# An attention and expert kernel with its row scatters placed elsewhere, long products of TensorE moved between short ones, and filler products in TensorE's waits

## Chip, cores and metric

The kernel runs on one core of a Trainium2 chip. The metric is the device time of one execution in microseconds.

## Reference

A block of two halves: a linear attention with two decaying states for each head, and a layer of 8 experts with capacity. There are 2 x 1024 tokens of width 128, all float32.

```python
h = _layernorm(x) * (1 + ca) + sa
x = x + ga * _L0_attn_ref(h, Wq, Wk, Wv, Wbeta, bbeta, Wo, bo, ln_gamma, ln_beta)
h = _layernorm(x) * (1 + cb) + sb
x = x + gb * _L0_ffn_ref(h, router_w, w1, w2)

# attention, 16 heads of 8, two states (c) a head, for each token t
M = M * b_t[:, :, None, None] + (k_t[:, :, None] * v_t[:, None, :])[:, None]
Z = Z * b_t[:, :, None] + k_t[:, None, :]
y = einsum('bd,bcde->be', q_t, M) / (einsum('bd,bcd->b', q_t, Z) + EPS)

# experts: two of eight for each token, 641 slots for each expert
logits = xf @ router_w.T
k_probs, k_idx = top_k(softmax(logits), 2)
rank = ...                      # how many pairs chose this expert before
buf = zeros((E, capacity, H)).at[flat_e, slot].add(dispatched)
h = silu(einsum('ech,ehf->ecf', buf, w1))
out_buf = einsum('ecf,efh->ech', h, w2)
combined = sum(out_buf[flat_e, slot] * keep * k_probs)
```

## The kernel before

The 2,048 tokens go through the attention in four groups of four tiles of 128 tokens. The decay is computed in blocks of 32 tokens, so TensorE (`pe`) runs very many short products: 128 of 32x32 by 9 columns in each `attention(g, t)`, 64 of 32x32 by 128 in each `scores(g, t)`. Each engine runs its own list of steps, and semaphores join them; `pe_body(g)` mixes the rest of group g with the projections and transposes of g + 1 and g + 2 (n and m). After a group's attention come its projection, second norm, the choice of experts and the slot of each token; then GpSimd (`pool`) writes the rows to their slots in DRAM with 8 indirect DMAs for each group (`dispatch`), the last group's in two halves. When all rows are out, the experts' slots are read back, and the eight experts follow (from about 246 us on). The bank `T6` holds the output of attention, `T4` and `T5` the transposes, banks 0 to 3 the scores.

Of the kernel before, what the change touches and what calls it, by code (L numbers as in the profile page):

```python
# [13 lines left out]
P = 128  # L14
# [14 lines left out]
TG = 4  # L29
# [125 lines left out]
def program(nc, x_d, wall_d, wo_d, rows_d, rwt_d, w1_d, w2_d, ct_d, wmod_d, const_d, bo_d, out_d):  # L155
# [14 lines left out]
    with ctx:  # L170
# [168 lines left out]
        T6 = ps[:, 6, :]  # L339
        T7 = ps[:, 7, :]  # L340
        O_ps = ps[:, 6, 0:H * E1]
        Z_ps = ps[:, 6, 256:256 + TG * HC]
        T7_top = ps[:, 7, 256:512]
        U_ps = ps[:, 7, 0:2 * BPT * PW].rearrange("p (a j w) -> p a j w", a=2, w=PW)

# [250 lines left out]
        def _(pool):  # L596
# [45 lines left out]

            pool.wait_ge(s_const, 16)
            keys_decayed(0)
            for g in range(GROUPS - 1):
                if g:
                    dispatch(whole(g - 1), 0, TG)
                else:
                    residual_bias(0)

                pool.wait_ge(u_ps.sem, u_ps.now(g))
                keys_decayed(g + 1)
                residual_bias(g + 1)

            dispatch(whole(GROUPS - 2), 0, TG)
            dispatch(half_a, half_a.lo, half_a.hi)
            dispatch(half_b, half_b.lo, half_b.hi)
# [40 lines left out]
        def _(act):  # L698
# [147 lines left out]
            def act_body(g, more):  # L846
                n = g + 1

                m = g + 2
                if more:  # L850
                    projections(n)
                    values(n)
                    block_values(n, 0, 2)
                    feature_exp(n)
                    query_factors(n)
                    block_factors(n)
                copy_scores(g, 2)
                if more:
                    key_factors(n)
                copy_scores(g, 3)  # L860
                if more:
                    query_factors_T(n)
                    keys_T(n)
                    block_values(n, 2, BPT)
                    if m < GROUPS:
                        normalised(m)
                    output_T(whole(g))
                    queries_T(n)
                    act.wait_ge(o_ps.sem, o_ps.now(g))
                    kept_input(n)  # L870
                    inv_std(whole(g), 0)
                    copy_scores(n, 0)
                    copy_scores(n, 1)
                    inv_std(whole(g), 1)
                    second_input(whole(g))
                    if m < GROUPS:
                        layer_input(m)
                    pair_rows(whole(g))
                    gap(whole(g))
                    if m < GROUPS:  # L880
                        softplus(m)
                else:
                    output_T(half_a)
                    inv_std(half_a, 0)
                    inv_std(half_a, 1)
                    second_input(half_a)
                    output_T(half_b)
                    pair_rows(half_a)
                    gap(half_a)
                    inv_std(half_b, 0)  # L890
                    inv_std(half_b, 1)
                    second_input(half_b)
                    pair_rows(half_b)
                    gap(half_b)
# [42 lines left out]
        def _(dve):  # L937
# [44 lines left out]
            def rope_products(g, lo=0, hi=TG):  # L982

                dve.wait_ge(raw_done.sem, raw_done.now(g, hi))
                uv = raw[:, lo:hi, 0:2 * DM].rearrange("p t (h r d) -> p t h r d", r=2, d=ROPE_HALF)
                for n, (m_, r, name) in enumerate(((m1, 0, "cos"), (m2, 1, "sin"), (m3, 0, "sin"), (m4, 1, "cos"))):
                    v_.tensor_tensor(m_[:, lo:hi], uv[:, :, :, r, :], rope_table(name, g, lo, hi), ALU.mult).then_inc(rope_a.sem, hi - lo)  # L987
                    if n == 0 and hi == TG:
                        block_rates(g)

            def block_rates(g):
# [208 lines left out]
            def dve_body(g, more):  # L1200
                n, m = g + 1, g + 2
                if g == 0:
                    gate_tables()
                if more:
                    rope_products(n, 0, TG // 2)
                normed(g, 0)
                if more:
                    rope_products(n, TG // 2, TG)
                    rotated(n)
                states(g, 2)  # L1210
                if more:
                    features(n)
                gated(g, 2)
                mask_states(g, 2)
                normed(g, 1)
                states(g, 3)
                mask_states(g, 3)
                gated(g, 3)
                if more:
                    queries_T(n)  # L1220
                    normed(g, 2)
                    decayed_queries(n)
                    factors_T(n)

                    dve.wait_ge(st_done.sem, st_done.now(g))
                    v_.tensor_scalar(state[:, 0], state[:, 0], K["keep"][:, bass.ds(n, 1)], None, ALU.mult).then_inc(carry_done.sem, 1)
                    normed(g, 3)
                    own_norm(whole(g))
                    gated(n, 0)
                    states(n, 0)  # L1230
                    second_statistics(whole(g))
                    mask_states(n, 0)
                    gated(n, 1)
                    states(n, 1)
                    second_norm(whole(g))
                    mask_states(n, 1)
                    choice(whole(g))
                    if m < GROUPS:
                        clipped_logits(m)
                    slot(whole(g))  # L1240
                    weights(whole(g))
                    counted(whole(g))
                else:
                    own_norm(half_a)
                    normed(g, 2)
                    second_statistics(half_a)
                    second_norm(half_a)
                    normed(g, 3)
                    choice(half_a)
                    own_norm(half_b)  # L1250
                    second_statistics(half_b)
                    second_norm(half_b)
                    slot(half_a)
                    counted(half_a)
                    weights(half_a)
                    choice(half_b)
                    slot(half_b)
                    weights(half_b)
# [185 lines left out]
        def _(pe):  # L1444
# [13 lines left out]
            def tr(out, in_, **kw):  # L1458
                return nc.tensor.transpose(out, in_, ident[0:in_.shape[0], 0:in_.shape[0]])  # L1459

            def norm_T(g):

                for t in range(TG):
# [16 lines left out]
            def project(g, lo, hi):  # L1480

                for t in range(lo, hi):
                    if t >= 2:
                        pe.wait_ge(raw_done.sem, raw_done.now(g, t - 1))
                    elif t and g == 0:
                        pe.wait_ge(zclamp.sem, zclamp.now(g))
                    elif t and g >= 2:
                        pe.wait_ge(row_done.sem, row_done.now(g - 2))
# [180 lines left out]
            def pe_body(g, more):  # L1669
                n, m = g + 1, g + 2  # L1670
                if more:
                    project(n, 1, TG)
                    exponents(n)
                adds(g, 2)
                scores(g, 2)
                attention(g, 1)
                adds(g, 3)
                scores(g, 3)
                if more:
# [6 lines left out]
                    decayed_query_T(n)  # L1686
                    out_project(whole(g))
                    scores(n, 0)
                    adds(n, 0)

                    pe.wait_ge(qiT_done.sem, qiT_done.now(n))
                    scores(n, 1)
                    adds(n, 1)
                    attention(n, 0)
                    second_T(whole(g))
                    if m < GROUPS:
                        norm_T(m)
                    route(whole(g))
                    if m < GROUPS:
                        logit_bias(m)  # L1700
                        decay_logits(m)
                        project(m, 0, 1)
                    ranks(whole(g))
                else:

                    pe.wait_ge(row_done.sem, row_done.before(g))
                    input_back(half_a)
                    output_T(half_a)
                    out_project(half_a)
                    attention(g, 2)  # L1710
                    attention(g, 3)
                    second_T(half_a)
                    input_back(half_b)
# [1 line left out]
                    route(half_a)  # L1715
                    out_project(half_b)
                    ranks(half_a)
                    second_T(half_b)
                    route(half_b)
                    ranks(half_b)  # L1720

            norm_T(0)
            pe.wait_ge(s_biasrow, 1)
# [11 lines left out]
                    f = mm(ps[:, 2, (2 * b + n) * DM:(2 * b + n + 1) * DM], c_rep[:, b, :], wmod[:, j * DM:(j + 1) * DM], start=True, stop=True)  # L1735
            f.then_inc(s_modb, 1)
            pe.wait_ge(s_small, 32)
            query_T(0)
            key_T(0, (T6, T7))
            pe.wait_ge(s_gate, 2)  # L1740
            pe.wait_ge(qx_done.sem, qx_done.now(0))
            pe.wait_ge(fqx_done.sem, fqx_done.now(0))
            pe.wait_ge(kT_done.sem, kT_done.now(0))
# [4 lines left out]
            scores(0, 1)  # L1748
            adds(0, 1)
            attention(0, 0)  # L1750
            norm_T(1)
            logit_bias(1)
            decay_logits(1)
# [114 lines left out]
```

## Time and profile before

| | us |
|---|---|
| median of 3 runs | 352.57 (351.59 to 354.25) |
| the profiled execution | 350.65, its span 348.8 |
| PE busy | 259.6 (74%) |
| DVE busy | 203.2 (58%) |
| ACT busy | 122.9 (35%) |
| POOL busy | 96.7 (28%) |
| mean granted TensorE clock | 0.738 of full speed |

PE is TensorE, PEld its weight loads, DVE VectorE, ACT ScalarE, POOL GpSimd. "Issue" is idle time for which the profile shows no awaited engine. A granted clock of 1.00 is 2.4 GHz, one of 0.50 is 1.2 GHz. L1552 is line 1552 of the kernel before; helpers such as the transpose (L1459) have one line for all their uses. L1594 and L1599 are `scores`, L1552 and L1559 `attention`, L1489 `project`, L617 the scatters.

### The profile page before, as it was taken

What the parts mean: (1) busy time and instruction counts of PE and PEld (TensorE: products, weight loads), DVE (VectorE), ACT (ScalarE), POOL (GpSimd) and SP (SyncE); (2) the same over time, 40 slices, a digit from 0 to 9 for tenths busy, and PEclk for the clock granted to TensorE, in tenths of its full rate; (3) what the DMA queues carried; (4) which work ended last, traced back from release to release, by engine and by line L of the source; (5) the groups of instructions that cost most, each with busy time, mean ns of one, the idle gap of its engine ahead of it and who ended that gap; (6) DMA issues with size and microseconds to landing.
All of it is one profiled execution on the core that took longest, in us unless ns stands there. A gap on an engine that the chain in (4) does not pass through costs nothing.

```text
span 348.8 us, 10938 instructions
## 1 busy us (share of the span) xinstructions
PE 259.6 (74%) x4578; PEld 203.6 (58%) x4578; DVE 203.2 (58%) x782; ACT 122.9 (35%) x274; POOL 96.7 (28%) x106
## 2 busy tenths in 40 slices
PE   4858788879979979969966457520689999999900
PEld 3556556757537757537855346410488888888800
DVE  5277798776556586638495425470665434344584
ACT  3357546642443643435432002230123333322300
POOL 0020014000274000354000620035035445554581
PEclk9985769685585685676685555555599999999965
DMA  6994000000010000010000100001312443521365
GB/s 212 344 393 201 5 0 7 4 4 2 9 48 11 4 4 3 16 49 4 4 5 2 36 29 5 2 15 47 113 54 87 120 124 92 165 83 39 134 226 160
DMA packets 18051, 24.95 MB, mean 72 GB/s; under 512 B 2663, under 2 KB 11256, under 8 KB 18002
## 3 DMA queue, kind: packets, MB, share of 16 engines
q1 hardware_dynamic: 15634, 20.02, 17.5%
q0 software_dynamic: 2368, 4.24, 3.8%
q8 instruction: 36, 0.59, 0.7%
q14 instruction: 13, 0.11, 0.1%
HBM read 12.62 MB, written 12.15 MB: 71 GB/s over the span
## 4 chain that ended last, share of the span: by engine, by line
PE 52%; DVE 13%; issue 13%; DMA 3%; ACT 2%; POOL 2%; SPq 0%; DVEq 0%; POOLq 0%
PE ps L1459 8%; PE ps L1552 8%; PE ps L1802 7%; PE ps L1785 7%; PE ps L1594 6%; PE ps L1489 3%; PE ps L1559 2%; PE ps L1579 2%; PE ps L1649 2%; DVE last_p L1386 2%; DVE arena L1021 2%; PE ps L1599 1%; POOL dispatched L617 1%; DMA arena<-pair_out 1%; PE ps L1627 1%
## 5 line engine op out<-in xcount | busy, mean ns | idle before, releaser
L617 POOL DMA_INDIRECT dispatched<-row,idx x32 | 33.1, 1033 | 129.9 <-DVE row L1163 88.9
L664 POOL DMA_INDIRECT pair_out<-arena,meta x40 | 39.6, 991 | 51.0 <-DVE arena L1377 36.8
L933 ACT ACTIVATE arena<-ps 128x385 f32<-128x385 f32 (+1 forms) x64 | 27.6, 439 | 68.5 <-PE ps L1785 57.8
L1552 PE MATMUL ps<-v,wts 32*32 32x9 f32 x2048 | 32.0, 190 | 17.3 <-issue 16.3
L1802 PE MATMUL ps<-w2t,arena 128*128 128x128 f32 x320 | 42.6, 281 | 2.4 <-DVE arena L1377 2.2
L1802 PEld LDWEIGHTS ps<-w2t,arena 128*128 128x128 f32 x320 | 39.9, 191 | 4.8 <-DVE arena L1377 3.6
L1552 PEld LDWEIGHTS ps<-v,wts 32*32 32x32 f32 x2048 | 29.3, 136 | 22.4 <-issue 22.2
L1785 PE MATMUL ps<-arena,w1t 128*128 128x256 f32 (+1 forms) x128 | 39.1, 447 | 1.1 <-issue 1.1
L1459 PE MATMUL ps<-const,arena 128*128 128x128 f32 x120 | 24.1, 349 | 16.3 <-DMA arena<-dispatched 12.4
L1785 PEld LDWEIGHTS ps<-arena,w1t 128*128 128x128 f32 x128 | 23.7, 197 | 11.3 <-issue 2.8
L1459 PEld LDWEIGHTS ps<-const,arena 128*128 128x128 f32 x120 | 19.0, 184 | 18.4 <-DMA arena<-dispatched 12.5
L816 ACT COPY s_sb<-ps 128x512 f32<-128x512 f32 x16 | 9.4, 585 | 48.8 <-PE ps L1594 42.0
L1377 DVE TENSOR_SCALAR arena<-ps,meta 128x128 f32<-128x128 f32 x35 | 11.6, 349 | 21.6 <-PE ps L1802 12.8
L1048 DVE SCALAR_TENSOR_TENSOR arena<-arena,dec,ps 128x18 f32<-128x18 f32 x128 | 19.7, 230 | 7.6 <-remote 7.3
L640 POOL TENSOR_TENSOR arena<-arena,ex 128x256 f32<-128x256 f32 x16 | 10.5, 686 | 41.4 <-ACT ex L769 23.0
L1489 PE MATMUL ps<-wall,hT 128*128 128x384 f32 x32 | 21.9, 852 | 0.0
L1594 PE MATMUL ps<-arena,fkT 32*32 32x128 f32 x512 | 17.4, 343 | 2.6 <-issue 2.3
L1594 PE MATMUL ps<-arena,kT 32*32 32x128 f32 x512 | 14.4, 332 | 4.6 <-issue 4.4
L1070 DVE SCALAR_TENSOR_TENSOR wts<-s_sb,ps 128x512 f32<-128x512 f32 x16 | 11.0, 686 | 11.1 <-ACT s_sb L816 8.1
L987 DVE TENSOR_TENSOR arena<-arena,const 128x256 f32<-128x256 f32 x32 | 12.9, 455 | 4.3 <-ACT arena L743 4.2
L1594 PEld LDWEIGHTS ps<-arena,fkT 32*32 32x32 f32 x512 | 10.8, 117 | 6.3 <-issue 4.8
L1489 PEld LDWEIGHTS ps<-wall,hT 128*128 128x128 f32 x32 | 9.6, 324 | 6.4 <-ACT arena L743 3.2
(188 smaller groups left out, 450.1 us busy)
## 6 DMA issues: line engine op xcount, KB each, us to landing
dispatched<-fill SPq DMA_DIRECT2D x12, 260.0 KB, 4.8
pair_out<-zero SPq DMA_DIRECT2D x6, 512.0 KB, 6.9
arena<-dispatched SPq DMA_DIRECT2D x8, 325.0 KB
w1t<-in_w SPq DMA_DIRECT2D x8, 256.0 KB
w2t<-in_w SPq DMA_DIRECT2D x8, 256.0 KB
arena<-pair_out SPq DMA_DIRECT2D x4, 512.0 KB
arena<-pair_out SPq DMA_DIRECT2D x4, 256.0 KB, 3.1
out<-arena SPq DMA_DIRECT2D x4, 256.0 KB, 3.0
```

What stands on the lines that cost most here:

```text
L617: pool.indirect_dma_start(disp_d, bass.IndirectOffsetOnAxis(ap=idx[:, p.g, t, k:k + 1], axis=0), row[:, p.g, t, k, :], None, bounds_check= ...
L664: pool.indirect_dma_start(pair_d, bass.IndirectOffsetOnAxis(ap=meta[:, u, a, 0:1].bitcast(U32), axis=0), orow[:, u, a, :], None, bounds_ch ...
L933: a_.activation(hid[:, u, f, c0:c0 + cn], ps[:, k % 4, 0:cn], ACT.Silu).then_inc(hid_done[u].sem, 1)
L987: v_.tensor_tensor(m_[:, lo:hi], uv[:, :, :, r, :], rope_table(name, g, lo, hi), ALU.mult).then_inc(rope_a.sem, hi - lo)
L1048: v_.scalar_tensor_tensor(state[:, (n + 1) % NB, a, :], state[:, n, a, :], dec[:, g % 2, at:at + 1], U_ps[:, a, j, :], ALU.mult, ALU.add). ...
L1377: v_.tensor_scalar(orow[:, u, a, :], row_bank(u, a)[:, 0:P], meta[:, u, a, 1:2], None, ALU.mult).then_inc(r_done[u].sem, 1)
L1459: return nc.tensor.transpose(out, in_, ident[0:in_.shape[0], 0:in_.shape[0]])
L1489: mm(proj_bank(g, t)[:, 0:3 * DM], hT[:, t * P:(t + 1) * P], wall[:, 0:3 * DM], start=True, stop=True).then_inc(proj.sem, 1)
L1552: mm(O_ps[r, h * E1:(h + 1) * E1], wts[r, t % 2, h, :], v1[r, g % 2, t, h, :], start=(h == 0), stop=False, skip_group_check=True, tile_pos ...
L1594: f = mm(ps[j * BLK:(j + 1) * BLK, hg, at:at + P], st(r), mv_(r), skip_group_check=True, tile_position=(hg * 32, j * BLK), **kw)
L1785: mm(ps[:, k % 4, 0:cn], w1t[:, u, f * P:(f + 1) * P], bT[:, u, c0:c0 + cn], start=True, stop=True).then_inc(up_ps[u].sem, 1)
L1802: m = mm(row_bank(u, a)[:, 0:P], hid[:, u, f, 1 + a * P:1 + (a + 1) * P], w2t[:, u, f, :], start=(f == 0), stop=(f == FT - 1))
```

## The change

- GpSimd: the scatters of group g - 1 now come after the decayed keys and the residual of g + 1, and wait for the first attention product of that group; those of the last group but one wait for all attention of the last group.
- TensorE: `norm_T(m)` moves ahead of `adds(n, 0)`, `logit_bias(m)` and `decay_logits(m)` ahead of `adds(n, 1)`, `project(m, 0, 1)` ahead of `route`, `exponents(n)` behind `scores(g, 2)`. The logits go to bank 4, not bank 6.
- ScalarE and VectorE: `layer_input(m)`, `softplus(m)`, `clipped_logits(m)` and `block_rates(g)` are moved to suit.
- `keep_streaming(bank, n)` runs n products of bf16 constants, 512 columns each, whose result nobody reads, at many points of TensorE's list; some have a new wait before them.

```diff
@@ banks
-        Z_ps = ps[:, 6, 256:256 + TG * HC]
+        Z_ps = ps[:, 4, 0:TG * HC]
@@ gpsimd
             keys_decayed(0)
+            residual_bias(0)
             for g in range(GROUPS - 1):
-                if g:
-                    dispatch(whole(g - 1), 0, TG)
-                else:
-                    residual_bias(0)
-
                 pool.wait_ge(u_ps.sem, u_ps.now(g))
                 keys_decayed(g + 1)
                 residual_bias(g + 1)
-
+                if g:
+                    pool.wait_ge(att_ps.sem, att_ps.now(g + 1, 1))
+                    dispatch(whole(g - 1), 0, TG)
+
+            pool.wait_ge(att_ps.sem, att_ps.now(GROUPS - 1))
             dispatch(whole(GROUPS - 2), 0, TG)
@@ scalar, act_body
                     copy_scores(n, 0)
+                    if m < GROUPS:
+                        layer_input(m)
                     copy_scores(n, 1)
                     inv_std(whole(g), 1)
+                    if m < GROUPS:
+                        softplus(m)
                     second_input(whole(g))
-                    if m < GROUPS:
-                        layer_input(m)
                     pair_rows(whole(g))
                     gap(whole(g))
-                    if m < GROUPS:
-                        softplus(m)
@@ vector, rope_products
-                    if n == 0 and hi == TG:
+                    if n == 3 and hi == TG:
                         block_rates(g)
@@ vector, dve_body
                     gated(n, 1)
+                    if m < GROUPS:
+                        clipped_logits(m)
                     states(n, 1)
                     second_norm(whole(g))
                     mask_states(n, 1)
                     choice(whole(g))
-                    if m < GROUPS:
-                        clipped_logits(m)
@@ tensor
+            def keep_streaming(bank, n):
+
+                for _ in range(n):
+                    mm(bank.rearrange("p (n c) -> p n c", c=P), ident_b[:], later_b[:].unsqueeze(1).to_broadcast([P, 4, P]), start=True, stop=True)
+
@@ tensor, project
-                    elif t and g == 0:
+                    elif t and g < 2:
                         pe.wait_ge(zclamp.sem, zclamp.now(g))
@@ tensor, pe_body
                     project(n, 1, TG)
-                    exponents(n)
                 adds(g, 2)
                 scores(g, 2)
+                if more:
+                    exponents(n)
                 attention(g, 1)
@@ tensor, pe_body
                     scores(n, 0)
-                    adds(n, 0)
-
                     pe.wait_ge(qiT_done.sem, qiT_done.now(n))
-                    scores(n, 1)
-                    adds(n, 1)
-                    attention(n, 0)
-                    second_T(whole(g))
                     if m < GROUPS:
                         norm_T(m)
-                    route(whole(g))
+                    keep_streaming(T6, 3)
+                    adds(n, 0)
+                    keep_streaming(T6, 3)
+                    scores(n, 1)
                     if m < GROUPS:
                         logit_bias(m)
                         decay_logits(m)
+                    adds(n, 1)
+                    attention(n, 0)
+                    if m < GROUPS:
+                        pe.wait_ge(zclamp.sem, zclamp.now(m))
+                    keep_streaming(T4, 2)
+                    second_T(whole(g))
+                    if m < GROUPS:
                         project(m, 0, 1)
+                    pe.wait_ge(w_done.sem, w_done.now(n, 2))
+                    keep_streaming(ps[:, 0, :], 2)
+                    route(whole(g))
+                    if m == GROUPS:
+                        keep_streaming(ps[:, 0, :], 3)
                     ranks(whole(g))
                 else:
 
                     pe.wait_ge(row_done.sem, row_done.before(g))
                     input_back(half_a)
                     output_T(half_a)
+                    pe.wait_ge(y_done.sem, y_done.now(g, 2))
+                    keep_streaming(T6, 5)
                     out_project(half_a)
                     attention(g, 2)
+                    pe.wait_ge(w_done.sem, w_done.now(g))
+                    keep_streaming(ps[:, 0, :], 4)
                     attention(g, 3)
@@ tensor, pe_body
                     ranks(half_a)
+                    keep_streaming(ps[:, 0, :], 12)
                     second_T(half_b)
+                    keep_streaming(ps[:, 0, :], 3)
                     route(half_b)
+                    keep_streaming(ps[:, 0, :], 5)
                     ranks(half_b)
+                    keep_streaming(ps[:, 0, :], 34)
@@ tensor, first group
             pe.wait_ge(s_small, 32)
+            keep_streaming(ps[:, 3, :], 8)
             query_T(0)
             key_T(0, (T6, T7))
             pe.wait_ge(s_gate, 2)
+            keep_streaming(ps[:, 3, :], 5)
@@ tensor, first group
             attention(0, 0)
+            keep_streaming(T4, 8)
             norm_T(1)
```

## Rows read from the trace of the kernel before

**Rows 1.** Waits of PE, 20 to 232 us (total, times, longest us).

```profile
PE ps L1552 <- issue: 16.3, 19, 1.9
PE ps L1594 <- issue: 6.7, 12, 1.1
```

**Rows 2.** Timelines of POOL and of PE, 193 to 214 us (start us, us).

```profile
193.51 1.01 POOL L617 DMA_INDIRECT dispatched<-row,idx  x1 [29.28 <-DVE row L1163]
194.83 0.97 POOL L617 DMA_INDIRECT dispatched<-row,idx  x1 [0.30 <-issue]
...
203.63 0.29 PE L1552 MATMUL ps<-v,wts 32*32 32x9 f32 x5 [1.16 <-issue]
...
212.07 1.89 PE L1552 MATMUL ps<-v,wts 32*32 32x9 f32 x128
```

**Rows 3.** Windows (us, busy PE, PEld, DVE, ACT, POOL, PEclk, DMA share, GB/s).

```profile
90.00:95.00 5.00, 4.75 (x12) 1.96 (x10) 3.86 (x19) 1.82 (x5) 1.37 (x1) 0.53 0.01 2
...
221.00:233.00 12.00, 6.18 (x27) 4.71 (x27) 8.56 (x52) 4.24 (x14) 0.97 (x1) 0.50 0.01 1
```

## The prediction

> Up to 246 us the kernel follows TensorE's instruction stream, except in the joins with VectorE and in the last group. The chain of waits gives PE most of the path, and "issue" gaps, in which PE waits for nothing the profile shows, cost 16.3 us ahead of the attention's short products (L1552) and 6.7 us inside the scores (L1594) [rows 1]. The gaps stand where GpSimd scatters rows, eight to a group, one every 1.3 us [rows 2]. Under them the short products of one attention tile took from 193.7 to 206.2 us; those of the next tile took 1.89 us without them [rows 2]. The same befell scores from 98.2 to 105.9 and from 149.4 to 157.0 us, whose clean neighbours took about 1.5 us.
>
> The change starts each group's scatters after the next group's first attention product. There PE runs second transposes, routing and projections, few and long. From 93.5 to 95 us a scatter lies over projections, and PE is busy for 4.75 of the 5 us [rows 3]. Gaps removed: 6.1 + 6.1 + 10.7, about 23 us. Given back: the second set starts near the old 183.8 us, lasts 10.3 us and still reaches the scores and the next attention (3 us); a little under the transposes and joins with VectorE (2 us). The third set starts when the last attention ends and needs 10.3 us; the old distance from there to the first scatter of the last group is about 11 us (221 to 231.9), so it just fits. Net 18 us.
>
> The fillers use PE's idle time and keep its clock up. Today it is granted 0.50, which is 1.2 GHz, from 181 to 250 us and in parts of every group before [rows 3]. Long products would shorten, short ones hardly; but fillers also stand in the path, and VectorE is then near its limit. I take 6 us, 2 of them where the experts begin. Sum: 352.6 - 18 - 6 = 328.6, say 329 us.
>
> The strongest way to the other side: the scatters delay the last group's rows and the fillers run at the low clock in front of ready products, so that both gains are eaten and the kernel takes 358 us.
>
> Range 318 to 341 us. Chances: faster 0.94, within 1% 0.04, slower 0.02.

## The result and the profile after

The changed kernel takes 332.79 us (median, 332.3 to 336.43) beside 352.08 us for the kernel before in the same comparison: a ratio of 0.9469, 95% interval 0.9386 to 0.9552, so 19.3 us less. Below, a run more than 1.5% above the fastest of its kernel counts as slow and stays out of the comparison of times. The forecast was 329 us, and its range of 318 to 341 us holds the time.

The head of the page of the changed kernel:

```profile
span 330.7 us, 11174 instructions
...
PE 263.8 (80%) x4695; PEld 197.8 (60%) x4695; DVE 202.7 (61%) x782; ACT 122.3 (37%) x274; POOL 96.2 (29%) x106
...
PEclk9998797759996597785877596769799999999965
```

The other engines' work is what it was. TensorE gained 117 filler products and is still busy only 4 us longer, while its clock is higher: 0.835 of full speed on average after 0.738. At the higher clock the short products are faster too. The same 128 products of an attention tile took 1.25 us where the granted clock was 1.00 and 1.89 us where it was 0.50 (timeline, then windows of the changed kernel):

```profile
96.48 1.25 PE L1557 MATMUL ps<-v,wts 32*32 32x9 f32 x128
109.29 1.89 PE L1557 MATMUL ps<-v,wts 32*32 32x9 f32 x128
```

```profile
96.40:97.80 1.40, 1.40 (x139) 1.34 (x141) 1.39 (x9) 1.12 (x2) 0.00 (x0) 1.00 0.00 0
109.20:111.20 2.00, 2.00 (x133) 1.89 (x136) 1.01 (x3) 2.00 (x5) 0.00 (x0) 0.50 0.03 8
```

The waits of PE in the changed kernel, 20 to 240 us (total, times, longest), which answer to [rows 1]. L1557 is the old L1552 (`attention`), L1599 the old L1594 (`scores`), L1459 the transposes, L1667 the ranks that give the slots:

```profile
PE ps L1667 <- issue: 7.6, 4, 4.2
PE ps L1604 <- DVE wts L1070: 6.9, 6, 2.2
PE ps L1599 <- issue: 3.9, 4, 1.1
PE ps L1654 <- ACT h2T L826: 3.6, 1, 3.6
...
PE ps L1459 <- DVE arena L1021: 3.3, 3, 1.6
PE ps L1557 <- issue: 3.1, 3, 1.5
```

The gaps ahead of short products fell from 16.3 + 6.7 = 23.0 us to 3.1 + 3.9 = 7.0 us. In their place stand waits for VectorE (L1070, L1021): TensorE now comes to the joins first. The longest wait ahead of the ranks, 4.2 us, lies in the tail and is looked at below.

Not all of the 23.0 us had lain under scatters. Sorted by time, the gaps listed in the timeline of the kernel before come to 13.7 us for those that end inside a series of scatters or up to 2 us behind it, and to 9.3 us for the others, such as one of 1.78 us that ends at 37.95 us and one of 1.86 us that ends at 220.12 us.

The timelines of POOL and PE in the changed kernel, where the second set of scatters lies (start, us), answer to [rows 2]:

```profile
171.52 1.29 POOL L617 DMA_INDIRECT dispatched<-row,idx  x1 [23.21 <-PE ps L1564]
...
180.76 0.97 POOL L617 DMA_INDIRECT dispatched<-row,idx  x1 [0.30 <-issue]
```

```profile
178.64 0.68 PE L1599 MATMUL ps<-arena,kT 32*32 32x128 f32 x19
180.17 0.42 PE L1599 MATMUL ps<-arena,kT 32*32 32x128 f32 x2 [0.84 <-issue]
181.58 0.43 PE L1599 MATMUL ps<-arena,kT 32*32 32x128 f32 x2 [0.99 <-issue]
183.01 0.53 PE L1599 MATMUL ps<-arena,kT 32*32 32x128 f32 x5 [0.99 <-issue]
```

Most of this set now lies over transposes and routing. Its last scatters still reach scores(3,2) and cost 2.8 us there; the gaps of [rows 2] in attention(3,1) are gone.

The windows of the two kernels, one row for each of the two middle groups, for the last group's attention and for the tail behind it (us, busy of PE, PEld, DVE, ACT, POOL, PEclk, DMA share, GB/s). Before:

```profile
82.00:133.00 51.00, 44.10 (x1014) 32.72 (x1013) 32.58 (x134) 22.46 (x48) 13.22 (x13) 0.67 0.04 13
133.00:184.00 51.00, 42.92 (x1009) 32.27 (x1013) 32.67 (x135) 20.92 (x44) 12.15 (x13) 0.67 0.04 14
184.00:221.00 37.00, 22.53 (x646) 17.75 (x639) 15.82 (x79) 4.32 (x11) 8.12 (x8) 0.50 0.05 17
221.00:242.00 21.00, 6.40 (x30) 4.87 (x30) 10.29 (x63) 5.26 (x14) 7.79 (x8) 0.50 0.07 23
```

After:

```profile
84.00:126.00 42.00, 36.09 (x1029) 27.90 (x1025) 32.65 (x136) 22.27 (x48) 4.12 (x5) 0.84 0.02 4
126.00:171.00 45.00, 37.00 (x1011) 27.55 (x1010) 33.20 (x137) 19.45 (x41) 12.69 (x13) 0.77 0.05 15
171.00:197.00 26.00, 20.95 (x645) 14.92 (x643) 15.32 (x76) 4.36 (x11) 8.08 (x8) 0.69 0.08 24
197.00:225.00 28.00, 19.41 (x89) 9.41 (x78) 10.37 (x64) 5.28 (x14) 15.57 (x16) 0.70 0.11 37
```

The groups get shorter by 9, 6 and 11 us. The tail gets longer by 7 us, although, fillers apart, it does the same work. There, behind the last attention, twelve scatters run in a row, and both ACT and DVE stop (timelines of the changed kernel, start and us):

```profile
209.51 0.56 ACT L826 ACTIVATE h2T<-ps,modc 128x256 f32<-128x256 f32 x1 [4.83 <-remote]
210.12 0.61 PE L1654 MATMUL ps<-rwt,h2T 128*128 128x8 f32 x4 [3.55 <-ACT h2T L826]
215.21 0.18 DVE L1111 COPY lg<-ps 128x16 f32<-128x16 f32 x1 [7.75 <-remote]
215.25 0.65 ACT L832 COPY row<-ps 128x256 f32<-128x256 f32 x2 [5.18 <-remote]
217.00 0.17 PE L1667 MATMUL ps<-msk,tri_b 128*128 128x16 bf16 x1 [4.24 <-issue]
```

TensorE had made these logits at 210.7 us. VectorE read them at 215.2 us, 2.0 us behind the end of the twelfth scatter (212.27 + 0.97 us). `<-remote` means that the view names no engine of this core as the releaser.

The trace of the kernel before shows such a stop too. TensorE ended the scores of one tile at 193.87 us, the scatters began at 193.51 us, and ScalarE, idle since 190.40 us, began to copy these scores only at 197.14 us:

```profile
192.79 1.08 PE L1594 MATMUL ps<-arena,fkT 32*32 32x128 f32 x32
197.14 0.59 ACT L816 COPY s_sb<-ps 128x512 f32<-128x512 f32 x1 [6.74 <-remote]
```

### The profile page after: what moved, and what is told of

The parts are those of the page before. It is cut to its first block, busy times and chain, and to the rows that moved or that the text cites. A ratio compares the mean times of both kernels' runs of the same rounds, so it can differ in the third digit from the quotient of the medians.

```text
span 330.7 us, 11174 instructions
## 1 busy us (share of the span) xinstructions
PE 263.8 (80%) x4695; PEld 197.8 (60%) x4695; DVE 202.7 (61%) x782; ACT 122.3 (37%) x274; POOL 96.2 (29%) x106
## 4 chain that ended last, share of the span: by engine, by line
PE 37%; DVE 24%; issue 11%; ACT 4%; DMA 4%; another core or an unknown queue 2%; POOL 2%; DVEq 0%; SPq 0%; POOLq 0%; ACTq 0%
PE ps L1459 7%; PE ps L1811 6%; PE ps L1828 6%; PE ps L1557 4%; PE ps L1599 3%; DVE arena L1021 2%; DVE arena L987 2%; DVE last_p L1386 2%; DVE arena L1059 2%; PE ps L1464 2%; PE ps L1494 2%; ACT arena L933 2%; PE ps L1564 1%; DMA arena<-pair_out 1%
## 5 line engine op out<-in xcount | busy, mean ns | idle before, releaser
L617 POOL DMA_INDIRECT dispatched<-row,idx x32 | 32.2, 1007 | 78.2 <-PE ps L1564 62.9
L1464 PE MATMUL ps<-later_b,ident_b 128*128 128x512 bf16 x117 | 36.2, 453 | 0.0
L1459 PE MATMUL ps<-const,arena 128*128 128x128 f32 x120 | 24.2, 350 | 6.6 <-DVE arena L1021 3.3
L1557 PE MATMUL ps<-v,wts 32*32 32x9 f32 x2048 | 25.8, 184 | 3.6 <-issue 3.1
L1557 PEld LDWEIGHTS ps<-v,wts 32*32 32x32 f32 x2048 | 23.9, 125 | 7.0 <-issue 6.3
L1459 PEld LDWEIGHTS ps<-const,arena 128*128 128x128 f32 x120 | 18.7, 183 | 10.0 <-DVE arena L1021 4.0
L1464 PEld LDWEIGHTS ps<-later_b,ident_b 128*128 128x128 bf16 x117 | 12.3, 113 | 15.1 <-issue 8.6
L1494 PE MATMUL ps<-wall,hT 128*128 128x384 f32 x32 | 16.9, 669 | 0.1
L987 DVE TENSOR_TENSOR arena<-arena,const 128x256 f32<-128x256 f32 x32 | 12.6, 454 | 3.7 <-ACT arena L743 3.5
L1070 DVE SCALAR_TENSOR_TENSOR wts<-s_sb,ps 128x512 f32<-128x512 f32 x16 | 10.9, 682 | 5.3 <-ACT s_sb L816 5.3
L1599 PE MATMUL ps<-arena,kT 32*32 32x128 f32 x512 | 11.0, 312 | 3.9 <-issue 3.9
L1604 PE MATMUL ps<-later_b,ident_b 128*128 128x128 bf16 x64 | 7.2, 243 | 8.2 <-DVE wts L1070 6.9
```

The costliest lines, as they stand in the source:

```text
L617: pool.indirect_dma_start(disp_d, bass.IndirectOffsetOnAxis(ap=idx[:, p.g, t, k:k + 1], axis=0), row[:, p.g, t, k, :], None, bounds_check= ...
L1464: mm(bank.rearrange("p (n c) -> p n c", c=P), ident_b[:], later_b[:].unsqueeze(1).to_broadcast([P, 4, P]), start=True, stop=True)
L1494: mm(proj_bank(g, t)[:, 0:3 * DM], hT[:, t * P:(t + 1) * P], wall[:, 0:3 * DM], start=True, stop=True).then_inc(proj.sem, 1)
L1557: mm(O_ps[r, h * E1:(h + 1) * E1], wts[r, t % 2, h, :], v1[r, g % 2, t, h, :], start=(h == 0), stop=False, skip_group_check=True, tile_pos ...
L1599: f = mm(ps[j * BLK:(j + 1) * BLK, hg, at:at + P], st(r), mv_(r), skip_group_check=True, tile_position=(hg * 32, j * BLK), **kw)
```

## The experiments

The theory: short products are held up when scatters lie over them, and that is most of the gain. The rival: the fillers and the moved long products bring it, by the clock. The kernel before took 350.34 us beside these runs (median of the five runs compared, 348.98 to 352.06 us), and 349.83 us beside the two single runs at the end.

### The scatters' new place alone

```diff
 (kernel before)
             keys_decayed(0)
+            residual_bias(0)
             for g in range(GROUPS - 1):
-                if g:
-                    dispatch(whole(g - 1), 0, TG)
-                ...
                 pool.wait_ge(u_ps.sem, u_ps.now(g))
                 keys_decayed(g + 1)
                 residual_bias(g + 1)
+                if g:
+                    pool.wait_ge(att_ps.sem, att_ps.now(g + 1, 1))
+                    dispatch(whole(g - 1), 0, TG)
+            pool.wait_ge(att_ps.sem, att_ps.now(GROUPS - 1))
             dispatch(whole(GROUPS - 2), 0, TG)
```

> The kernel before with GpSimd's part of the change alone: the scatters start after the next group's first attention product; no filler, no product of TensorE moved. Theory 1 (the gaps inside the short products come from the scatters that lie over them, and taking them away is most of the gain): 333 to 339 us, and the issue gaps ahead of the attention's and the scores' short products fall from 23 us to under 8. Rival (the gain is that of the fillers and of the moved long products, by the clock): 347 us or more.

Measured: 340.07 us beside 350.34 us, ratio 0.9703 (0.966 to 0.9746): 10.3 us less. That is neither 347 us nor 333 to 339 us, but 1 us past the theory's end. The profile is of its longest run, 343.14 us. The waits of PE, 20 to 240 us:

```profile
PE ps L1552 <- issue: 14.5, 10, 2.2
...
PE ps L1594 <- issue: 4.4, 6, 0.9
```

The sum of 18.9 us misses the "under 8" that was expected. There are two kinds of gap. Those inside a series of scatters or up to 2 us behind it fell from 13.7 to 2.5 us; those elsewhere grew from 9.3 to 16.4 us. The timelines show the second kind, with no scatter near it. The gap of 2.19 us ends at 177.80 us, and the next scatter starts at 179.40 us; the gap of 1.86 us ends at 208.90 us, before the scatters that start at 210.73 us:

```profile
177.80 0.24 PE L1552 MATMUL ps<-v,wts 32*32 32x9 f32 x8 [2.19 <-issue]
...
195.02 0.28 PE L1552 MATMUL ps<-v,wts 32*32 32x9 f32 x3 [1.38 <-issue]
...
208.90 0.22 PE L1552 MATMUL ps<-v,wts 32*32 32x9 f32 x1 [1.86 <-issue]
```

These three stand near the end of a run of 128 short products. Taking the scatters away does not remove them. What makes them was not tested.

### The changed kernel with the scatters put back

The edit is the reverse of the one above, in the changed kernel.

> The changed kernel with GpSimd's list put back: scatters as in the kernel before, fillers and moved products kept. Theory 1: the gaps of 6 us in two groups' scores and of about 10 us in the last group's attention come back, 345 to 354 us. Rival (fillers and long products carry the gain): under 338 us.

Measured: four runs of 344.3, 349.62, 350.78 and 351.42 us, of which only the fastest is compared, so no ratio is given. It is 6.0 us below the kernel before (350.34 us), 11.5 us above the changed kernel, 0.7 us under the theory's range and 6.3 us above the rival's. So the larger part of the gain is gone, but some of it stays with fillers and moves. The profile is of the run of 351.42 us and shows the price larger than the comparison does. The gaps ahead of short products are back at 11.5 + 6.0 = 17.5 us. The timelines show the old ones in attention(3,1), and a second price at 93 to 105 us, where scatters lie over another join:

```profile
203.47 0.29 PE L1557 MATMUL ps<-v,wts 32*32 32x9 f32 x4 [1.12 <-issue]
204.90 0.29 PE L1557 MATMUL ps<-v,wts 32*32 32x9 f32 x5 [1.14 <-issue]
```

```profile
104.65 0.19 DVE L993 TENSOR_TENSOR sums<-ps,const 128x32 f32<-128x32 f32 x1 [8.90 <-remote]
104.90 1.65 PE L1508 MATMUL ps<-rate,const 128*128 128x128 f32 x6 [3.86 <-DVE sums L993]
106.08 1.15 ACT L776 ACTIVATE arena<-arena,one_neg 128x1024 f32<-128x1024 f32 x1 [9.69 <-DVE arena L1002]
```

This set of scatters ran from 92.9 to 103.3 us. VectorE stood for 8.9 us and went on 1.4 us behind it. The product that it waited for (L1502) had ended at 98.69 us, so 2.9 us of this are its wait for TensorE, and for 6.0 us it stood with its input ready. In the kernel before TensorE made this product ahead of the scores, and VectorE used it at once (95.70 and 95.74 us); in the moved order it comes behind the scores. The 8.9 us are seen in this run of 351.42 us alone.

### No fillers

```diff
             def keep_streaming(bank, n):
-                for _ in range(n):
+                for _ in range(0):
```

> The changed kernel with every filler product left out, their waits and all moves kept. Theory 1: the scatters' gain stays; the granted clock falls back from 0.835 to about 0.75, which lengthens the long products by some 1 to 3 us a group: 334 to 341 us. Rival (the fillers' clock is most of the gain): 345 us or more. A third reading (fillers stand in the path and cost as much as they give): within 1% of 332.8 us.

Measured: 338.13 us beside 350.34 us, ratio 0.9643 (0.9588 to 0.9698), clock 0.758 in the profiled run: inside the theory's range. Against the scatters' place alone, the moved products bring 1.9 us by the medians, and the two intervals overlap, so that part isn't clear of the noise. The changed kernel's ratio (0.9386 to 0.9552) lies apart from this one, so the fillers do bring time. The gaps ahead of short products are 8.6 + 3.1 us (waits of PE, 20 to 240 us):

```profile
PE ps L1557 <- issue: 8.6, 7, 2.2
...
PE ps L1599 <- issue: 3.1, 5, 1.0
```

The clock is not all that the fillers change. In the last group's attention, from 173.8 to 205.8 us, gaps with no awaited engine ahead of the attention's products came to 3.9 + 2.0 = 5.9 us (L1557, L1564); with the fillers it was 0.2 us. That matches the gain of 5.4 us in this stretch. In the first of the middle groups the gaps fell by 0.7 us only and the stretch by 3.6 us; there the clock is the nearer cause.

### No fillers in the tail

```diff
                     ranks(half_a)
-                    keep_streaming(ps[:, 0, :], 12)
                     second_T(half_b)
-                    keep_streaming(ps[:, 0, :], 3)
                     route(half_b)
-                    keep_streaming(ps[:, 0, :], 5)
                     ranks(half_b)
-                    keep_streaming(ps[:, 0, :], 34)
```

> The changed kernel without the 54 fillers behind the first half's ranks in the last group (12, 3, 5 and 34). In the changed kernel VectorE waited 7.7 us for the second half's logits there, 4.5 us after TensorE had made them. If the twelve scatters in a row hold ScalarE and VectorE up: the wait stays above 5 us and the time is 332 to 336 us, with the first expert's products slower. If the fillers do it: the wait falls to the 2 to 3 us of the half's own work and the time falls to 326 to 330 us.

Measured: 332.34 us beside 350.34 us, ratio 0.9491 (0.9428 to 0.9554). The time is that of the changed kernel (ratio 0.9469) and lies in the first reading's range, so the 54 fillers of the tail show no worth, while those ahead of it are worth 338.13 - 332.34 = 5.8 us (intervals apart). The wait came in another form than either side expected: VectorE read the logits without the long wait, and then stood twice, about 2 us each, in the middle of its short steps (timeline):

```profile
212.35 0.17 DVE L1122 CAST ef<-ix 128x4 f32<-128x4 uint32 x1 [2.02 <-remote]
212.37 0.20 ACT L837 ACTIVATE de<-dl 128x2 f32<-128x2 f32 x1 [1.99 <-remote]
214.44 0.19 DVE L1124 TENSOR_TENSOR oh<-const,ef 128x32 f32<-128x32 f32 x1 [1.93 <-remote]
215.22 0.17 PE L1667 MATMUL ps<-msk,tri_b 128*128 128x16 bf16 x1 [5.52 <-issue]
```

The tail, from the end of the last attention to the end of the last scatter, took 24.9 us here, 27.5 us in the changed kernel and 20.8 us before. So fillers alone do not make the stops, but the tail was 2.6 us longer with them in these profiles; 0.9 us of that comes back in the experts (106.9 us from there on without them, 106.0 us with them). The sums of the gaps also tell how far one profile can be trusted: this kernel has the same list as the changed one up to the tail, and its gaps ahead of short products up to there are 3.9 + 5.6 = 9.5 us instead of 7.0 us.

### The last scatters later

```diff
             dispatch(whole(GROUPS - 2), 0, TG)
+            pool.wait_ge(prow_done.sem, prow_done.now(half_b.step))
             dispatch(half_a, half_a.lo, half_a.hi)
```

> The changed kernel, but the scatters of the last group's two halves wait until the second half's slots are known; the eight of the group before start as in the changed kernel. There, twelve scatters run in a row behind the last attention, and from its end to the second half's last slot value it takes 21.8 us, with a stop of ScalarE and VectorE that ends at 215.2 us, 2 us behind the twelfth. Theory (scatters hold up the other engines' instructions): the stop ends about 5 us sooner, so that stretch falls to 16 to 18 us; the time stays within 3 us of 332.8 us, as the scatters come later. Rival (the fillers or TensorE's list make the stop): the stretch stays near 22 us and the time grows by about 3 to 5 us.

Measured: 330.87 us in one run beside 349.83 us. From the end of the last attention (195.8 us) to the second half's last slot value (211.8 us) it takes 16.1 us, within the theory's range. The wait of VectorE fell from 7.75 to 2.74 us, and what of it lies behind the end of the logits' products from 4.5 to 1.7 us (timeline):

```profile
208.15 0.17 DVE L1112 COPY lg<-ps 128x16 f32<-128x16 f32 x1 [2.74 <-remote]
```

The same wait moved up ahead of `dispatch(whole(GROUPS - 2), 0, TG)` leaves no scatter over the tail:

> The changed kernel, but all last sixteen scatters wait until the second half's slots are known. No scatter lies over the last group's tail. Theory: from the end of the last attention to the second half's last slot value it takes 14 to 17 us (14.3 us in the kernel before, 21.8 us in the changed one), and the sixteen scatters behind it make the kernel 337 to 343 us. Rival (fillers make the stop): that stretch stays near 22 us, 345 us or more.

Measured: 338.94 us in one run beside 349.83 us. The stretch takes 209.6 - 196.1 = 13.5 us, a little under the theory's range and shorter than the 14.3 us of the kernel before, with all fillers in it; no stop of this kind is left. The time, as expected, is lost to sixteen scatters that then stand alone.

The DMA view shows what moves during such a stop. The changed kernel, 198 to 216 us, twelve scatters:

```profile
DMA packets 384, 0.80 MB, mean 44 GB/s; under 512 B 192, under 2 KB 192, under 8 KB 384
## 3 DMA queue, kind: packets, MB, share of 16 engines
q0 software_dynamic: 384, 0.80, 13.3%
```

The kernel with all scatters late, 196 to 210 us, no scatter:

```profile
DMA packets 2, 0.03 MB, mean 2 GB/s; under 512 B 0, under 2 KB 0, under 8 KB 0
## 3 DMA queue, kind: packets, MB, share of 16 engines
q8 instruction: 2, 0.03, 0.9%
```

In the same work, the queues that the page calls "instruction" moved two packets without scatters and none under them. The Trainium skill, "CRC Debugging", section "Comparing the Two Runs", calls queue 14 that of the DMAs that refill the sequencers' instructions; the page here lists q14 and q8 under that kind. The first thought is that a stopped engine waits for such a refill, held back behind scatters. The rows do not bear it out. In the changed kernel VectorE and ScalarE went on at 215.2 us, and the next packet of that kind moved only after 217.6 us; with the last eight scatters late they went on at 208.15 us, and it moved after 210.5 us. In the kernel before, such packets did move inside a series of scatters (one between 98.6 and 98.9 us, one between 194.5 and 195.0 us). What the long stops share is that they ended when the series was over: the last packets of the scatters' queue started before 214.2 us and before 207.8 us. Other stops ended while a series still ran, such as that of ScalarE at 197.14 us in the kernel before. So it is shown that scatters stop these engines; how they do it stays open.

## Why the prediction was right, and where a term was off

**The main cause.** The change gained 19.3 us (352.08 to 332.79 us), and the larger part comes from where the scatters lie: 10.3 to 11.5 us. With GpSimd's new order alone the kernel took 340.07 us beside 350.34 us, 10.3 us less. With the scatters alone put back, the changed kernel took 344.3 us in the one run that can be compared, 11.5 us more than with them moved. The fillers ahead of the tail bring another 5.8 us: without any filler the kernel took 338.13 us, without those of the tail 332.34 us. The moved products bring 1.9 us by the medians, which is not clear of the noise.

The profiled executions by stretch, from the timelines (us; ends of the first attention product of groups 1, 2 and 3, of the last attention product, of the last scatter, and of the kernel). The row of the scatters' place alone is of a run of 343.14 us, 3 us above its median, and that with the scatters put back of one of 351.42 us, 7 us above the run that is compared:

| | to att(1,0) | to att(2,0) | to att(3,0) | to att(3,3) | tail | experts |
|---|---|---|---|---|---|---|
| before | 81.8 | 51.1 | 51.5 | 36.6 | 20.8 | 107.0 |
| scatters' place alone | 83.2 | 47.4 | 47.9 | 31.3 | 24.4 | 107.1 |
| changed, no fillers | 84.0 | 45.3 | 44.6 | 32.0 | 24.6 | 107.1 |
| changed | 84.1 | 41.7 | 44.9 | 26.6 | 27.5 | 106.0 |
| changed, scatters put back | 83.1 | 51.7 | 53.4 | 34.1 | 20.8 | 106.6 |

**Point by point.**

- *TensorE's short products show gaps where scatters lie over them: right. That all 23 us of such gaps stand there: wrong.* With the scatters put back, one attention tile of the last group again showed gaps of 1.1 us every 1.4 us. But in the trace of the kernel before only 13.7 of the 23.0 us lie inside a series of scatters or just behind it. With the scatters moved and nothing else, 18.9 us of gaps stood in the profile: 2.5 us of the first kind, and 16.4 us with no scatter near, after 9.3 us before. Sums of 11.7 us with the moved products too and of 7.0 us with the fillers followed, in one profile each; two kernels with the same list up to the tail differ by 2.5 us in this sum.
- *Net gain of the new place, 18 us (23 us removed, 5 us given back): mis-sized, measured 10.3 us.* In the profiles three groups gained 3.7 + 3.6 + 5.3 = 12.6 us. Worked out from the timelines, the 22.9 us that three tiles had cost over their clean neighbours did go, and two things came back: 4.0 us where the second set of scatters reached one tile's scores (5.5 us instead of 1.5 us), for which the forecast had 3 us, and 6.6 us more gaps with no scatter near in these groups, for which it had nothing. That leaves 12.3 us. The tail took another 3.6 us back, and the stretch ahead of the groups 1.4 us. Why gaps with no scatter near grew is open; the profile is of a run 3 us above its median.
- *The third set of scatters "just fits" between the last attention and the last group's slots: this step failed.* It fits GpSimd, but not ScalarE and VectorE. They stopped while the scatters ran, so the second half's slots came 21.7 us behind the last attention instead of 14.3 us, and the tail grew from 20.8 to 27.5 us. With the last eight scatters held back until the slots were known, that stretch fell to 16.1 us; with all sixteen held back, to 13.5 us. Scatters and fillers together cost more than each alone: the twelve scatters without fillers in the tail made it 18.6 to 19.1 us, the fillers without scatters 13.5 us. The forecast put no price on it, but named a delay of the last group's rows as the way to the other side. The trace of the kernel before could have warned: under its scatters ScalarE began to copy finished scores 3.3 us late.
- *The fillers and the clock, 6 us: right in size,* 5.8 us for those ahead of the tail, *and only in part by the clock.* In the first of the middle groups the granted clock was 0.69 without and 0.84 with the fillers, and that stretch took 45.3 and 41.7 us. The Trainium skill, "TensorE: Matmul & The Clock Gate", Part 1, says that a gate on TensorE's clock is set by how busy the engine is. The trace agrees there. In the second it was 0.77 either way, and nothing was gained (44.6 and 44.9 us). In the last group's attention the 5.4 us gained match gaps with no awaited engine, which fell from 5.9 to 0.2 us; how fillers do away with them is open, and no forecast had them. Two of the six us were put where the experts begin. That was off: the experts' stretch fell by 1.0 us, and the tail's 54 fillers, which were to bring it, brought nothing in the end (ratios of 0.9491 without and 0.9469 with them, the intervals overlap).
- *Long products would shorten by the clock, short ones hardly: wrong in its second half.* The 128 short products of an attention tile took 1.25 us at a granted clock of 1.00 and 1.89 us at 0.50.
- *Fillers that stand in the path: not seen ahead of the tail, 2.6 us in the tail.* The stretch to the first attention product of group 1 grew from 81.8 to 84.1 us, but it was as long without any filler (84.0 us), and 81.0 to 82.6 us in three more kernels whose lists are the same up to there. So these 2 us are within what one execution differs from the next.

The forecast was 4 us too low because the scatter term was 7 to 8 us too large. About 2 us of that may have been made good by the moved products, which the sum had not priced apart from the fillers; the filler term came out right with a part of its mechanism missing, which is luck in part.

## What to carry to other kernels

The indirect DMAs on GpSimd cost the other engines time here (10.3 us by their place alone), although they share no data with the products that they held up. Find the stretches where an engine waits for nothing while a series of scatters runs, and try the series over few, long instructions. Check every engine in the new place, not only the one that was freed, above all a chain of many small steps of VectorE and ScalarE: it cost 4 us in this tail, and 7 us together with the fillers. Before all idle time is put down to a cause, sort the gaps by whether the cause was there; 9.3 of 23.0 us had no scatter near. Fillers paid 5.8 us between real products here, and nothing in a tail whose steps wait for VectorE and ScalarE.

## What the hardware showed beyond the forecast

- A series of scatters stops ScalarE and VectorE as well as TensorE. Under twelve in a row VectorE stood for 7.75 us, 4.5 us of them with its input ready, and went on 2.0 us behind the last; under eight it stood for 2.74 us, 1.7 us with its input ready. With no scatter over the same steps there was no such wait.
- During the twelve scatters no packet of the "instruction" queues moved for 18 us, and the same work without scatters had two in 14 us. But the stopped engines went on before the next such packet, at 215.2 us against 217.6 us at the earliest.
- Runs of 128 short products can stand for 1.9 to 2.2 us near their end with no scatter about. With the scatters moved alone, gaps with no scatter near came to 16.4 us. With moved products and fillers too they were 3.1 us, in one profile each.
- The short products of an attention tile follow the clock: 1.25 us at 1.00, 1.89 us at 0.50.
